# The expert pass of a graph and mixture-of-experts layer: one pass over all batches, results scattered in token order

**Trace summary.** How to read it: one execution, slowest core, us unless ns; L and a number is a source line. 1 busy time by engine, 2 the same in 40 slices (tenths; PEclk the granted TensorE clock), 3 DMA queues, 4 the chain that set the end, 5 groups by cost and what they waited for, 6 DMA issues and landing times.

```text
span 656.1 us, 18661 instructions
## 1 busy us (share of the span) xinstructions
PE 536.0 (82%) x5043; PEld 416.9 (64%) x5044; DVE 518.0 (79%) x1509; ACT 409.9 (62%) x958; POOL 346.5 (53%) x353
## 2 busy tenths in 40 slices
PE   1877989898788876467999999999988999899640
PEld 1555556566566554146788888888877886666440
DVE  2478787788778788787799999999889997799433
ACT  2777666566666555475767677676655676888500
POOL 5123677777777777672000000000777777888874
PEclk9998898898998989669999999999989999999865
DMA  8574555555545535324233333333444543645322
GB/s 248 162 212 143 164 168 168 185 187 193 187 162 162 195 116 170 103 71 129 79 88 96 88 88 88 88 96 88 125 111 128 133 132 95 168 132 132 88 65 64
DMA packets 102755, 86.94 MB, mean 132 GB/s; under 512 B 11390, under 2 KB 82963, under 8 KB 102723
## 3 DMA queue, kind: packets, MB, share of 16 engines
q1 hardware_dynamic: 94242, 69.03, 35.0%
q0 software_dynamic: 8480, 17.53, 9.4%
HBM read 53.50 MB, written 28.18 MB: 124 GB/s over the span
## 4 chain that ended last, share of the span: by engine, by line
POOL 35%; PE 32%; DVE 13%; issue 13%; ACT 4%; DMA 2%; SPq 0%; POOLq 0%; DVEq 0%; ACTq 0%
POOL work L472 23%; POOL expert_rows L446 9%; PE ps L1307 6%; PE ps L1143 5%; PE ps L1291 4%; PE ps L1310 3%; PE ps L1293 3%; PE ps L1292 3%; POOL rs L430 2%; DVE work L653 2%; PE ps L1111 2%; PE ps L1280 2%; DVE work L663 1%; DMA bt_row<-in_L_gnn_b_t_dram 1%; DVE stats L676 1%
## 5 line engine op out<-in xcount | busy, mean ns | idle before, releaser
L472 POOL DMA_INDIRECT work<-expert_out,y_idx x128 | 151.3, 1182 | 196.9 <-DMA expert_out<-y_sb 158.2
L616 ACT ACTIVATE adj_sb<-ps,b 128x256 f32<-128x256 f32 x312 | 122.6, 475 | 77.0 <-PE ps L1293 63.3
L446 POOL DMA_INDIRECT expert_rows<-xr,idx x128 | 134.3, 1049 | 64.6 <-issue 35.6
L1307 PE MATMUL ps<-w,h_hi 128*128 x624 | 107.1, 273 | 6.6 <-DVE h_lo L1050 6.1
L1050 DVE TENSOR_TENSOR h_lo<-adj_sb,h_hi 128x1024 f16<-128x1024 f32 x78 | 95.6, 1225 | 2.7
L1291 PE MATMUL ps<-xb,w 128*128 128x256 f16 x312 | 85.9, 275 | 3.0 <-issue 1.4
L1310 PE MATMUL ps<-w,h_lo 128*128 x624 | 85.9, 219 | 0.0
L1293 PE MATMUL ps<-xb,w 128*128 128x256 f16 x312 | 85.6, 274 | 0.0
L1292 PE MATMUL ps<-xb,w 128*128 128x256 f16 x312 | 85.6, 274 | 0.0
L1247 PE MATMUL ps<-w,h_hi 128*128 128x128 f16 x256 | 49.9, 235 | 22.4 <-DVE h_lo L877 22.2
L1143 PE MATMUL ps<-w_gnn,work 128*128 128x384 f32 x128 | 65.5, 598 | 1.2 <-DVE work L695 1.2
(11 more groups left out here) (166 smaller groups left out, 1203.7 us busy)
## 6 DMA issues: line engine op xcount, KB each, us to landing
adj_sb<-in_adj_dram SPq DMA_DIRECT2D x16, 1024.0 KB, 5.8
rows_sb<-expert_rows SPq DMA_DIRECT2D x78, 128.0 KB
expert_out<-y_sb SPq DMA_DIRECT2D x78, 128.0 KB
work<-in_x_dram SPq DMA_DIRECT2D x32, 256.0 KB, 2.9
x_all<-work SPq DMA_DIRECT2D x16, 256.0 KB, 3.6
xn_t<-xc SPq DMA_DIRECT2D x16, 256.0 KB, 6.0
xcb<-xn_t SPq DMA_DIRECT2D x16, 256.0 KB, 3.2
out_dram<-x_all SPq DMA_DIRECT2D x16, 256.0 KB, 2.4
```

What stands on the lines that cost most here:

```text
L446: pool.indirect_dma_start(rows, bass.IndirectOffsetOnAxis(ap=idx[:, p, j:j + 1], axis=0), xr[:, p, j % T].rearrange("p h d -> p (h d)"), N ...
L472: pool.indirect_dma_start(yg[:, r, j], None, ys[g], bass.IndirectOffsetOnAxis(ap=y_idx[:, g, n:n + 1], axis=0)).then_inc(gathered[r], 16)
L616: last = act.activation(h_sb[:, q, c, 0:BLK], ps[:, 2 * q + c // 2, (c % 2) * BLK:(c % 2 + 1) * BLK], ACT.Gelu, bias=b1[:, bass.ds(e * FC ...
L1307: pe.matmul(ps[:, 4 + q, 2 * s * D:2 * (s + 1) * D], h_hi[:, q, c, s * P:(s + 1) * P], w, start=(c == 0 and s == 0), stop=False)
```

**Old kernel.**

| what | value |
|---|---|
| median of three runs | 659.08 us (658.44 to 663.4) |
| span of the profiled execution | 656.1 us (its own time is not listed apart from the three) |
| PE (TensorE matmul) busy | 536.0 us, 82% |
| DVE (VectorE) busy | 518.0 us, 79% |
| ACT (ScalarE) busy | 409.9 us, 62% |
| POOL (GpSimd) busy | 346.5 us, 53% |
| mean DMA rate | 132 GB/s |

**Task.**

```python
# x (16, 512, 128), adj (16, 512, 512), experts: 128 -> 512 -> 128
n = layernorm(x)
norm = (adj.sum(-1) + 1e-6) ** -0.5
hom = (adj @ ((n @ theta) * norm)) * norm
gate = sigmoid(n @ W_t + b_t)
x = x + elu(gate * hom + (1 - gate) * (n @ W_h))
n = layernorm(x)
shared = gelu(n @ W1s + b1s) @ W2s + b2s
topw, topi = top_k(softmax(n @ Wr), 2)          # weights divided by their sum
routed = sum over the two of topw * (gelu(n @ W1p[e] + b1p[e]) @ W2p[e] + b2p[e])
out = x + shared + routed
```

**Modification.** The two groups become one pass. The number of blocks, an upper bound that holds for any routing, goes from 47 + 31 = 78 to 71. Each scattered row carries four more fp16 places, two fp32 numbers: twice its token number, and its first expert. VectorE makes of them, block by block, the place of each result row in token order (`destinations`); GpSimd scatters each block's results to these places, two indirect DMAs of 128 rows for each block. The last stage loads a batch's results as one plain DMA of 512 KB. All additions of routed results are now in the last stage. `make_indices`, the saves of `keep` and the early count of the first group are gone; count and tables are made once, after the first stage.

```diff
-GROUP_BATCHES = (10, 6)
+META = 4
+SAVES = 4
-    NBLKS = [(2 * n * S - E) // BLK + E for n in GROUP_BATCHES]
...
+    RW = 2 * D + META
+    NK = (2 * NB * S - E) // BLK + E
...
 # SyncE
-            def block_out(g, n, q):
-                sp.wait_ge(y_done, BLK0[g] + n + 1)
-                sp.dma_start(ys[g][bass.ds(n * BLK, BLK), :].rearrange("(s p) d -> p s d", p=P), y_sb[:, q]).then_inc(y_saved[q], 16)
...
                 if not first:
                     sp.wait_ge(rows_turned, k - 1)
+                    sp.wait_ge(dest_made, k - 1)
...
+            def y_in(b):
+                r = b % RING
+                if b >= RING:
+                    sp.wait_ge(sh_add, 2 * T * (b - RING + 1))
+                sp.dma_start(yg[:, r], ytok[2 * S * b:2 * S * (b + 1), :].rearrange("(t p k) d -> p t k d", p=P, k=2)).then_inc(gathered[r], 16)
...
+            for r in range(SAVES):
+                sp.wait_ge(y_saved[r], 16 * 2 * ((NK + SAVES - 1 - r) // SAVES))
             for i in range(NB - EARLY):
+                for b in (2 * i, 2 * i + 1):
+                    if b < NB:
+                        y_in(b)
...
 # GpSimd
-            for g in range(GROUPS):
-                pool.wait_ge(indices, 3 * (g + 1))
...
-                    for j in range(2 * T):
-                        n = (b - FIRST[g]) * 2 * T + j
-                        pool.indirect_dma_start(yg[:, r, j], None, ys[g],
-                                                bass.IndirectOffsetOnAxis(ap=y_idx[:, g, n:n + 1], axis=0)).then_inc(gathered[r], 16)
+            for k in range(NK):
+                pool.wait_ge(y_done, k + 1)
+                for h in range(2):
+                    pool.indirect_dma_start(ytok, bass.IndirectOffsetOnAxis(ap=dest[:, 2 * k + h:2 * k + h + 1], axis=0),
+                                            y_sb[:, k % SAVES, h], None, bounds_check=SPARE - 1, oob_is_err=False).then_inc(y_saved[k % SAVES], 16)
...
 # VectorE
+            def destinations(k, turn, q):
+                dve.wait_ge(rows_in[q], 16 * (turn + 1))
+                dve.scalar_tensor_tensor(out=dest[:, bass.ds(2 * k, 2)], in0=rows_meta[:, q, :, 1], scalar=t_ef[:, bass.ds(k, 1)],
+                                         in1=rows_meta[:, q, :, 0], op0=ALU.is_equal, op1=ALU.add).then_inc(dest_made, 1)
...
+                for i in range(SAVES):
+                    k = SAVES * turn + i + 1
+                    destinations(k + 4, 2 * turn + (i + 5) // 2, (i + 1) % 2)
+                    split(k, (i + 1) % 2, False)
+                    y_to_sbuf(k - 1, turn, i, i % 2)
...
-                if add_after(k - BLK0[-2]) is not None:
-                    add_up(add_after(k - BLK0[-2]))
...
-            count_own(GROUPS - 1)
+            count_out()
+            make_tables()
             shared_split(1)
-            count_out(GROUPS - 1)
...
-            for g in range(GROUPS):
-                make_indices(g)
```

More of the change, by code:

```diff
@@ L47, in build @@
     E = Wr.shape[1]
-    assert D == P and S == 512 and F == 512 and E == 8 and NB == sum(GROUP_BATCHES) and NB % 2 == EARLY % 2 == 0
-    FIRST = [sum(GROUP_BATCHES[:g]) for g in range(GROUPS + 1)]
+    assert D == P and S == 512 and F == 512 and E == 8 and NB % 2 == EARLY % 2 == 0
     REG = NB * S + BLK
-    NBLKS = [(2 * n * S - E) // BLK + E for n in GROUP_BATCHES]
[L54 to L57, removed]
+    RW = 2 * D + META
+    NK = (2 * NB * S - E) // BLK + E
     PADROW = E * REG
-    MAXB = BG * S // BLK
-    rows = nc.dram_tensor("expert_rows", (PADROW + BLK, 2 * D), F16, kind="Internal").ap()
-    ys = [nc.dram_tensor(f"expert_out{g}", (NBLKS[g] * BLK, D), F32, kind="Internal").ap() for g in range(GROUPS)]
+    MAXB = NB * S // BLK
+    SPARE = 2 * NB * S
+    rows = nc.dram_tensor("expert_rows", (PADROW + BLK, RW // 2), I32, kind="Internal").ap()
+    ytok = nc.dram_tensor("expert_out", (SPARE + BLK, D), F32, kind="Internal").ap()
     xc_dram = nc.dram_tensor("xn2_t", (NB * P, 2 * S), F16, kind="Internal").ap()
@@ L149, in build @@
         t_end = sb("t_end", [P, E])
[L150 to L155, removed]
+        t_delta = sb("t_delta", [P, E])
+        t_past = sb("t_past", [P, NK, E])
+        t_eraw = sb("t_eraw", [P, NK])
+        t_used = sb("t_used", [P, NK])
+        t_off = sb("t_off", [P, NK])
+        t_row = sb("t_row", [P, NK])
         tab_e = sb("tab_e", [P, NK], I32)
@@ L225, in steps @@
                 body(half)
-        def add_after(n):
-            return (n - 5) // 3 if n >= 5 and (n - 5) % 3 == 0 and (n - 5) // 3 < ADDS_IN_C else None
         def adds(i):
-            left, periods = NB - ADDS_IN_C, NB - EARLY
-            return [ADDS_IN_C + n for n in range(left) if round(n * (periods - 1) / (left - 1)) == i]
+            periods = NB - EARLY
+            return [n for n in range(NB) if round(n * (periods - 1) / (NB - 1)) == i]
         def final_in(i):
@@ L334, in _ @@
             sp.wait_ge(pad_rows, 1)
+            sp.wait_ge(spare_rows, 1)
             for e in range(E):
                 row = sp.value_load(tab_pad[0:1, e:e + 1], min_val=0, max_val=PADROW - BLK)
-                sp.dma_start(rows[bass.ds(row, BLK), :].rearrange("(s p) c -> p s c", p=P), zeros16[:]).then_inc(pad_zeroed, 16)
-            sp.wait_ge(tables, TABLES * GROUPS + 2)
+                sp.dma_start(rows[bass.ds(row, BLK), :].rearrange("(s p) c -> p s c", p=P), zeros16[:].bitcast(I32)).then_inc(pad_zeroed, 16)
+            sp.wait_ge(tables, TABLES)
             sp.wait_ge(pad_zeroed, 16 * E)
@@ L348, in block_in @@
                     sp.wait_ge(rows_turned, k - 1)
-                sp.dma_start(rows_sb[:, q], rows[bass.ds(row, BLK), :].rearrange("(s p) c -> p s c", p=P)).then_inc(rows_in[q], 16)
-            def block_out(g, n, q):
-                sp.wait_ge(y_done, BLK0[g] + n + 1)
-                sp.dma_start(ys[g][bass.ds(n * BLK, BLK), :].rearrange("(s p) d -> p s d", p=P), y_sb[:, q]).then_inc(y_saved[q], 16)
[L355 to L359, removed]
-            for g in range(GROUPS):
[L361 to L369, removed]
+                    sp.wait_ge(dest_made, k - 1)
+                sp.dma_start(rows_sb[:, q].bitcast(I32), rows[bass.ds(row, BLK), :].rearrange("(s p) c -> p s c", p=P)).then_inc(rows_in[q], 16)
+            for k in range(2):
+                block_in(k, k, True)
+            for b in range(4, EARLY + 2):
+                xc_in(b)
+            with sp.Fori(1, NK // 2) as half:
+                for q in range(2):
+                    block_in(2 * half + q, q, False)
+            for k in range(NK // 2 * 2, NK):
+                block_in(k, k % 2, False)
+            def y_in(b):
[3 more added lines that the diff above has]
+                sp.dma_start(yg[:, r], ytok[2 * S * b:2 * S * (b + 1), :].rearrange("(t p k) d -> p t k d", p=P, k=2)).then_inc(gathered[r], 16)
             def out_to(b):
@@ L391, in _ @@
             pool.wait_ge(const_made, 2)
+            pool.iota(zeros16[:, :, 2 * D:2 * D + 2].bitcast(F32), [[P, 2], [1, 1]], base=SPARE, channel_multiplier=1, allow_small_or_imprecise_dtypes=True).then_inc(spare_rows, 1)
+            for p in range(2):
+                pool.iota(xr_meta[:, p, :, 0:1], [[2 * P, T], [1, 1]], base=-2 * S * p, channel_multiplier=2, allow_small_or_imprecise_dtypes=True).then_inc(const_made, 1)
             pool.dma_start(b1_rows[0:E * FC, :], b1p.rearrange("e (c p) -> (e c) p", p=P)).then_inc(bias_in, 16)
@@ L395, in _ @@
             pool.dma_start(b2s_bc[:], b2s.rearrange("(a d) -> a d", a=1).to_broadcast([P, D])).then_inc(bias_in, 16)
-            pool.dma_start(rows[PADROW:PADROW + BLK, :].rearrange("(s p) c -> p s c", p=P), zeros16[:]).then_inc(empty_zeroed, 16)
+            pool.wait_ge(spare_rows, 1)
+            pool.dma_start(rows[PADROW:PADROW + BLK, :].rearrange("(s p) c -> p s c", p=P), zeros16[:].bitcast(I32)).then_inc(empty_zeroed, 16)
             pool.memset(ident[:], 0.0).then_inc(const_made, 1)
@@ L635, in _ @@
                     xb_to_sbuf(2 * half + q + 2, q, False)
-            for q in range(2):
-                gelu(NK - 2 + q, q, False)
+            for k in range(2 * (NK // 2 - 1), NK):
+                gelu(k, k % 2, False)
+                if k + 2 < NK:
+                    xb_to_sbuf(k + 2, k % 2, False)
             act.wait_ge(split_done, NK)
@@ L806, in choose @@
                 if s3:
-                    least(9)
+                    least(r_idx[:], 9)
                 if s2:
@@ L881, in shared_out @@
                 dve.wait_ge(x2_saved[b % 2], 16 * (b // 2 + 1))
-                dve.scalar_tensor_tensor(out=x2_all[:, b], in0=ps[:, 4 + b % 2], scalar=1.0 / WS, in1=x2_all[:, b],
+                dve.scalar_tensor_tensor(out=x2_all[:, b], in0=ps[:, 4 + side(b)], scalar=1.0 / WS, in1=x2_all[:, b],
                                          op0=ALU.mult, op1=ALU.add).then_inc(sh_comb, 1)
@@ L904, in count_out @@
-            def count_out(g):
-                dve.wait_ge(count_done, g + 1)
```

(152 more changed lines are left out.)

182 lines of the change are left out of this document (60 added, 122 removed).

**Effect.** Change in run time: -5.1%.

| | before | after |
|---|---|---|
| median | 658.76 us (658.04 to 663.4, 4 runs) | 626.21 us (624.79 to 627.25, 4 runs) |
| span of the profiled execution | 656.1 us | 624.4 us (its own time 626.19) |
| first result of the expert pass | 320.1 us | 325.1 us |
| last result of the expert pass | 555.6 us | 533.3 us |
| from there to the end of the span | 100.5 us | 91.1 us |

The changed kernel takes 0.949 of the time before (95% interval 0.945 to 0.952). The span is 31.7 us shorter: the pass begins 5.0 us later, lasts 27.3 us less (208.2 us for 70 periods, where it was 235.5 for 77), and what follows it is 9.4 us shorter.

The account below looks back on a forecast made before the run. TensorE was to bound the pass (2.92 us a block, 3.0 taken), VectorE the last stage. Pass end at 531, plus 72 of VectorE, 8 of waits and 4 for the store: 615 us span, plus 3: 618 us, range 604 to 642.

Parts of the forecast that it names:

- The bound of the pass and its period, 3.0 us: Expert pass: TensorE limits at 2.92 us a block, VectorE and GpSimd just under; 3.0 us a block taken.
- The new VectorE operation of each block, put at 0.15 us: Expert pass: one small added VectorE operation a block, about 0.15 us, bringing VectorE to some 2.85 us.
- GpSimd keeps up with two scatters a block, forecast at 2.76 us a pair: Expert pass: scatters at the 1.38 us pitch of the pass's gathers, 2.76 us a pair, under TensorE's 2.92.
- The rival that would have made the kernel slower: Expert pass: scatters at 1.82 us each, 3.64 us a block, 45 us more, about 663 us; chance of slower 0.05.
- The start of the pass, forecast 1 us later: Start of the expert pass: 1 us later than the first result at 320.1 us; last block's result at 531 us.
- The last stage, forecast at 72 us of VectorE, 8 of waits and 4 for the store: After the pass: VectorE's splits, additions and outputs 72 us, some 8 us of waits, 4 us for the last store.
- the 8 us of waits: Last stage: some 8 us of waits for the last scatters, loads and gelu.
- The sum: Whole kernel: 531 + 72 + 8 + 4 = 615 us of span, and 3 us more as measured: 618 us.
- ScalarE's gelus: Last stage: 96 gelus at 0.71 us make 68 us, less than VectorE's 72 us.
- The 3 us added from the span to the measured time: Whole kernel: measured time 3 us above the 615 us span, giving 618 us.
- the forecast span of 615: Whole kernel: span of 615 us, from 531 + 72 + 8 + 4.

**Why the prediction was right: the pass was, the last stage's waits were not.**

**The main cause.** Two things make the kernel 32.6 us faster. First, GpSimd's 128 gathers no longer stand between the expert pass and the end: with plain loads in their place and nothing else changed, the kernel before went from 658.0 to 637.8 us. Second, the expert pass has seven blocks fewer, in a kernel in which everything behind the pass waits for its last block: with seven empty blocks put back the changed kernel went from 626.2 to 645.3 us. The third part of the change, the additions moved from the pass to the last stage, costs: in the two-group kernel with plain loads, moving them took it from 637.8 to 645.0 us, a size that is rough, as the runs of the latter spread over 8 us. From there to the changed kernel is 18.8 us, about the price of the seven blocks (19.1). That the two agree so well is in part luck: in the traces the start is 4.1 us later and what follows the pass 3.9 us longer, and the pass is 25.3 us shorter, 4.5 more than seven periods of 2.97 us, most likely because ten loads of 512 KB at once had stalled it. So −20.2, +7.2 and −18.8 us are the way from 658.0 to 626.2; the last is what remains, and was not measured by itself.

**The bound of the pass and its period, 3.0 us: right.** TensorE was busy 98% of it, VectorE 93%, and 208.2 us over 70 periods make 2.97 us. The new VectorE operation of each block, put at 0.15 us without a row, took 0.22 us, and VectorE still stayed below TensorE.

**GpSimd keeps up with two scatters a block, forecast at 2.76 us a pair: right in its consequence, the size a little low.** The 142 scatters were busy 148.9 us with 59.0 us of issue between them, 2.93 us a pair, just inside the period. The rival that would have made the kernel slower, scatters at the 1.82 us of the last stage's gathers, did not come. In the trace of before, from 570 to 600 us, each gather of 2.62 us began during one of VectorE's 2.28 us splits of the shared expert's hidden layer (into fp16 high and low halves), and those between took 0.94 to 0.97 us; in the pass VectorE's split is half as large, 1.23 us, and the 142 scatters took 1.05 us on average. With plain stores instead, the pass took 209.2 us, no less, so even this near miss cost the pass nothing.

**The start of the pass, forecast 1 us later: mis-sized, it was 5.0 us, and most of the cause stays open.** From the last output of the shared expert ahead of the pass to the first result it takes 12.2 us, before 10.3; VectorE waits there for the loads of later blocks' rows, to make their destinations, ahead of the first block's split. The other 3.1 us lie ahead of that output. The tables of all 71 blocks are now made ahead of the split of the shared expert's batch 1, for which TensorE waits up to 3.9 us. With that split moved ahead of the tables, the way from the count of the experts' rows to the first result shrank from 38.0 to 36.7 us, in one profiled execution each; TensorE's wait for it fell to 1.5 us, but it then waited 4.1 us for the next batch's split, now behind the tables. So the order of the two is worth some 1 us, and what the tables cost in all was not measured.

**The last stage, forecast at 72 us of VectorE, 8 of waits and 4 for the store: the step that failed is the 8 us of waits.** The work was right, 70.05 us busy, and the end took 2.6 us behind VectorE's last output, not 4. The waits were 19.8 us (15.4 for ScalarE, 2.7 for the first load of results, 1.7 for the last block), so that it took 91.1 us and not 84 (busy times of successive operations overlap a little, so the parts add up to more). The sum had priced ScalarE's gelus and found them shorter than VectorE's work, but not asked what TensorE's inputs, the shared expert's rows, queue behind. SyncE issues them in order, and TensorE waited 10.0 us for them in three places. The longest wait, 6.9 us, came first: that input was issued behind the wait for the last scatters and two loads of results, and VectorE in turn stood still for 6.1 us. In the two others, 1.6 us each, three batches apart, the input of a batch went behind a store that waits for VectorE's additions and behind two loads of 512 KB, so that a loop closed on itself. With the inputs issued ahead, the stores two periods later and no work left out, the kernel took 615.2 us, TensorE's waits for these inputs were gone, and VectorE's waits fell to 10.0 us. The Trainium skill says on the page "DMA: Bandwidth & Descriptors", section "Anatomy of one DMA — SWDGE (gpsimd) path", that DMA engines do not wait on semaphores, and that the issuing sequencer does so before it dispatches; the trace agrees, in that one input's issue comes at 563.13 us, after the store's at 561.5 and the two loads', although TensorE had done with its buffer, in the matmuls of two batches before, at 557.5 us. The Trainium skill's page "Perfetto Trace Analysis", section "DMA Optimizations", proposes one issuing engine for inputs and another for outputs; no run here tried that.

**The late scatters.** Part of the waits is that the first load of results is issued 8.5 us after the last result in SBUF: two scatters behind GpSimd's small backlog, and 2.69 us for the last to land. With plain stores in place of the scatters it was 3.0 us and the kernel took 622.4 us, so this lateness is worth 3.8 us of the whole time (6.0 us of what follows the pass, in the traces). In the sum it stood within the 8 us, too small.

**The 3 us added from the span to the measured time: 1.8 us** (624.4 and 626.19). Against the sum's terms, start +4.0, pass −1.8 and last stage +7.1 make 9.3 us over the forecast span of 615; the sum's total was low by 8.2 us of 626.2.

**What to carry to other kernels.**

When an engine's long tail is taken off the end, price again the stage that becomes the end, and not by the busy time of its fullest engine alone: follow each of its inputs to the queue that issues it, and see what that queue waits for before. A pass that all else waits for pays for every block, also for blocks that only pad an upper bound. Work moved out of a pass that TensorE limits is a gain only if the stage that receives it is not limited by the engine that does the work; here VectorE did it and was the busiest engine there.

**What the runs showed of the hardware.**

An indirect DMA took GpSimd no less time when its rows were dropped than when they were written. With seven empty blocks added, whose rows all lie out of bounds, the last 14 scatters took 0.98 us (nine of them) to 1.99 us each, where the median of all 156 was 978 ns; meanwhile, from 541 to 555 us, the core moved 2 GB/s, against 86 from 500 to 520 us. Of GpSimd's time, a plain store of 128 KB took 0.71 us, two indirect ones of 64 KB together 1.96 us (medians).

With ten plain loads of 512 KB issued within 7.7 us during the pass, the core moved 295 GB/s from 458 to 472 us and its DMA engines were busy 91%; TensorE, which then waited for block rows, was busy 10.5 of the 14 us. In the kernel before it was busy all 14 of them, at 126 GB/s and 49%.
